# Attention steps ahead of whole convs, and copies of shifted rows on GpSimd, in a two-layer attention kernel

## The edit

Steps of the first three quads are moved so that nearly all stand ahead of a whole conv. The copies of low parts go from VectorE to GpSimd, with a semaphore of their own; a conv's first part now holds all 10 terms of high parts, its second the 5 of low ones. VectorE's copies for the first two convs are spread among the direct units. In the finishing loop direct product 2 is formed ahead of the first product with the convs' heads, and normalisation runs one chunk further ahead. The last quad's copy of the projected weights comes later. The first projection takes all high terms before the low ones. GpSimd clears the padding after its affine chunks.

```diff
...
+DIRECT_COPIES = {1: (0, 0), 3: (0, 1), 5: (1, 0), 7: (1, 1)}
...
-FIRST = 8
+FIRST = 2 * TAPS
...
             steps = []
-            for q in range(QUADS):
-                steps += {5: [("trans", q, 0)], 6: [("trans", q, 1), ("kv", q, 0)], 7: [("kv", q, 1)], 8: [("sel", q, 0)],
-                          9: [("den", q, 0), ("p", q, 0)], 10: [("den", q, 1)]}.get(s - 2 * TY * q, [])
...
-                      3: [("norm", 0, 1), ("high", 0, 0), ("scale", last, 0)],
+                      3: [("norm", 0, 1), ("high", 0, 0), ("scale", last, 0), ("keep", last, 0)],
...
+                    sp.wait_ge(s_pad, (img + 1) * TY * RB * 3)
...
-                        if ty == 1 and q >= 2:
+                        if ty == 2 and q >= 2:
...
+            def shifted_low(pp, n):
+
+                m = n % 2
+                pool.wait_ge(s_ct[m], (pp * (CONVS // 2) + n // 2 + 1) * 32)
+                for low, to in ((32, 0), (64, 96)):
+                    pool.tensor_copy(CT[to:to + 32, m, :, 1, 0:NB * WP],
+                                     CT[low:low + 32, m, :, 1, WP:(NB + 1) * WP]).then_inc(s_ctl, 1)
+                pool.wait_ge(s_ctl, 2 * (pp * CONVS + n) + 2)
...
+                        if s == 0:
+                            shifted_low(pp, 0)
+                        if s % 2 == 0 and s // 2 + 1 < CONVS:
+                            shifted_low(pp, s // 2 + 1)
+
+                    take_q(pp, 4)
                     for c in range(4, NC + 4):
-                        if c < NC:
-                            take_q(pp, c)
+                        if c + 1 < NC:
+                            take_q(pp, c + 1)
...
+                    normal_high(pp, 2)
+                    invert(pp, 3)
+                    if last_pair(img, pair):
+                        rstd(img * 2 + 3)
                     for d in range(NC):
                         if d == 0:
                             for h in range(2):
@@ -893,12 +919,10 @@
                         if d >= 2:
                             act.wait_ge(s_fo, pp * NC + d - 1)
                         act.activation(QAS[:, 0, d % 2, :], attended(d), ACT.Copy).then_inc(s_fah, 1)
-                        if 2 <= d + 1 < NC:
-                            normal_high(pp, d + 1)
                         if 3 <= d + 2 < NC:
-                            invert(pp, d + 2)
-                        if d == 1 and last_pair(img, pair):
-                            rstd(img * 2 + 3)
+                            normal_high(pp, d + 2)
+                        if 4 <= d + 3 < NC:
+                            invert(pp, d + 3)
...
-            def lower_rows(pp, n):
+            def shifted_rows(pp, n, low):
 
                 m = n % 2
+                to = {32: 0, 64: 96}[low]
                 dve.wait_ge(s_ct[m], (pp * (CONVS // 2) + n // 2 + 1) * 32)
-                for h in range(2):
-                    for to, low in ((0, 32), (96, 64)):
-                        V.tensor_copy(CT[to:to + 32, m, :, h, 0:NB * WP],
-                                      CT[low:low + 32, m, :, h, WP:(NB + 1) * WP]).then_inc(s_cth, 1)
+                V.tensor_copy(CT[to:to + 32, m, :, 0, 0:NB * WP],
+                              CT[low:low + 32, m, :, 0, WP:(NB + 1) * WP]).then_inc(s_cth, 1)
...
-                lower_rows(pp, 0)
                 for u in range(DU):
-                    if u == DU - 1:
-                        lower_rows(pp, 1)
                     dve.wait_ge(s_dt, pp * DU + u + 1)
                     if u >= 2:
                         dve.wait_ge(s_dkv, pp * DU + u - 1)
                     V.tensor_scalar(VTb[0:TP, u % 2, :, :, 0:32],
                                     PS[0:TP, DBANK[u % 2] + 1, :].rearrange("p (j g m) -> p j g m", j=4, g=4),
                                     MX[0:TP, 1, 1:2], None, ALU.mult).then_inc(s_dv, 1)
+                    if u in DIRECT_COPIES:
+                        n, j = DIRECT_COPIES[u]
+                        shifted_rows(pp, n, (32, 64)[j])
...
-                        if what == "p":
+                        if what == "p" and q < QUADS - 1 or what == "keep":
...
-                        lower_rows(pp, n + 1)
+                        for low in (32, 64):
+                            shifted_rows(pp, n + 1, low)
...
+                if last:
+                    variance(img * 2 + 3)
                 normal(pp, 2)
+                normal_low(pp, 2)
+                relu_q(pp, 4)
                 dve.wait_ge(s_fah, pp * NC + 1)
                 V.tensor_tensor(QAS[:, 1, 0, :], attended(0), QAS[:, 0, 0, :].bitcast(F32), ALU.subtract).then_inc(s_fal0, 1)
-                if last:
-                    variance(img * 2 + 3)
-                for c in range(1, NC + 3):
-                    d = c - 1
-                    if 4 <= c + 2 < NC:
-                        relu_q(pp, c + 2)
-                    if 2 <= d < NC:
-                        normal_low(pp, d)
-                    if 3 <= d + 1 < NC:
-                        normal(pp, d + 1)
+                for c in range(2, NC + 3):
+                    if 3 <= c + 1 < NC:
+                        normal(pp, c + 1)
                     if last and c == AHEAD_DVE:
                         chunk0(img + 1, 0)
                     d = c - 3
@@ -1206,6 +1227,10 @@
                             xs = rows(X[:, k, :], HB8 * bh, HB8, t)
                             V.scalar_tensor_tensor(out=xs, in0=PS[:, OBANK[d % 3] + k, :].rearrange("p (b w) -> p b w", w=W),
                                                    scalar=VEC[:, 7, k:k + 1], in1=xs, op0=ALU.mult, op1=ALU.add).then_inc(s_fin, 1)
+                    if c + 3 < NC:
+                        relu_q(pp, c + 3)
+                    if 3 <= c + 1 < NC:
+                        normal_low(pp, c + 1)
...
                 if u == 0:
+                    pe.wait_ge(s_pad, (pp // PAIRS + 1) * TY * RB * 3)
                     pe.wait_ge(s_plo, pp * TY * NC + units_of(1))
...
-                    pe.wait_ge(s_lo1, img * NC + 2 * c + 2)
-                    for n in range(RB):
-                        ty, t, _ = unit(n)
-                        i = 0
-                        for k in range(KT):
-                            for a, b in SPLIT:
-                                last = MM_(PS[:, n, c * width:(c + 1) * width].rearrange("p (c b w) -> p c b w", c=2, w=W), W1[:, a, k, ty, :],
-                                           XN[:, 2 * c:2 * c + 2, b, k, :].rearrange("p c (b t w) -> p c b t w", t=RB, w=W)[:, :, :, t, :],
-                                           start=(i == 0), stop=(i == 3 * KT - 1))
-                                i += 1
-                        if c == NC // 4 - 1:
-                            last.then_inc(s_pj, 1)
+                    for b in range(2):
+                        if b == 0:
+                            pe.wait_ge(s_hi1, img * NC + 2 * c + 2)
+                        else:
+                            pe.wait_ge(s_lo1, img * NC + 2 * c + 2)
+                        for n in range(RB):
+                            ty, t, _ = unit(n)
+                            for k in range(KT):
+                                for a in ((0, 1), (0,))[b]:
+                                    last = MM_(PS[:, n, c * width:(c + 1) * width].rearrange("p (c b w) -> p c b w", c=2, w=W),
+                                               W1[:, a, k, ty, :],
+                                               XN[:, 2 * c:2 * c + 2, b, k, :].rearrange("p c (b t w) -> p c b t w", t=RB, w=W)[:, :, :, t, :],
+                                               start=((a, b, k) == (0, 0, 0)), stop=((b, k) == (1, KT - 1)))
+                            if c == NC // 4 - 1 and b == 1:
+                                last.then_inc(s_pj, 1)
...
-                        pe.wait_ge(s_cth, 4 * (pp * CONVS + n) + 2 * ch + 2)
+                        if ch == 0:
+                            pe.wait_ge(s_cth, 2 * (pp * CONVS + n) + 2)
+                        else:
+                            pe.wait_ge(s_ctl, 2 * (pp * CONVS + n) + 2)
...
-                for d in range(NC + 1):
-                    if 3 <= d + 2 < NC:
-                        denominator(pp, d + 2)
-                    if d == 2 and last_pair(img, pair):
-                        pe.wait_ge(s_gvar, img * 2 + 3)
-                    if 2 <= d < NC:
-                        direct(pp, d)
-                    if d >= NC - 1 and last_pair(img, pair):
+                denominator(pp, 3)
+                if last_pair(img, pair):
+                    pe.wait_ge(s_gvar, img * 2 + 3)
+                direct(pp, 2)
+                for e in range(NC):
+                    if e >= NC - 2 and last_pair(img, pair):
                         pe.wait_ge(s_fln, pp * NC + NC - 1)
-                        chunk0(img + 1, d - NC)
-                    e = d - 1
+                        chunk0(img + 1, e + 1 - NC)
                     if e == 0:
                         pe.wait_ge(s_pa, (pp + 1) * QUADS)
```

(53 more changed lines are left out.)

## The program it belongs to

```python
x = x + conv_attention(gn(x), ...)           # layer 0, 4 heads of 32
y = gn(x)                                    # layer 1
qkv = einsum('oc,bchw->bohw', w_qkv, y)      # 768 channels
dw = conv 5x5, padding 2, one filter per channel (qkv)
agg = einsum('goi,bgihw->bgohw', w_pw, dw)   # 96 groups of 8 channels
ms = concat([qkv, agg])                      # 64 heads of 8
q, k, v = relu, relu, plain parts of ms per head
kv = sum over positions of k * [v, 1]
out = (q @ kv)[:-1] / ((q @ kv)[-1] + 1e-15)
x = x + batch_norm(einsum(w_proj, out))
```

## The kernel as it stood

| | |
|---|---|
| time, median of 3 runs | 969.22 us (968.63 to 974.6) |
| profiled execution: its own time, its span | 969.36 us, 967.5 us |
| TensorE matmuls busy | 775.7 us (80%) |
| VectorE busy | 693.6 us (72%) |
| ScalarE busy | 454.7 us (47%) |
| GpSimd busy | 309.1 us (32%) |
| conv matmuls (L1582), 5760 in 48 convs | 183.3 us |
| VectorE copies of shifted rows (L1079), 192 | 160.0 us, mean 0.83 us |
| GpSimd products (L672), 24 | 31.0 us, mean 1.29 us |
| issue to landing of CT's DMA (median) | 4.1 us |

### One profiled run, no edit

The page is one execution under the profiler, slowest core; times in us unless marked ns, Lnnn a source line. Parts: engine busy times, 40 slices in busy tenths (PEclk is TensorE's granted clock), DMA queues, the critical chain, the costliest instruction groups (busy, mean ns, idle before and its releaser), DMA issues.

```text
span 967.5 us, 27077 instructions; the slowest of 8 cores (953.7 to 967.5 us)
## 1 busy us (share of the span) xinstructions
PE 775.7 (80%) x11810; PEld 451.9 (47%) x11810; DVE 693.6 (72%) x1076; ACT 454.7 (47%) x702; POOL 309.1 (32%) x331
## 2 busy tenths in 40 slices
PE   0688775988787998878798988498878799887877
PEld 0366333464344646434455743246434464634445
DVE  5899487658668755788887848765766875567676
ACT  0786574534336442222677748353533644322263
POOL 0769687001114200111487508800111420001142
PEclk9999796989999999999998979699999999999999
DMA  8032510216541022875156000021554102146506
GB/s 267 20 122 69 138 69 0 63 35 139 123 107 46 1 63 57 206 195 120 23 160 212 3 1 1 0 52 41 132 135 108 45 1 56 42 109 154 108 22 174
DMA packets 50469, 82.71 MB, mean 85 GB/s; under 512 B 5296, under 2 KB 33712, under 8 KB 49328
## 3 DMA queue, kind: packets, MB, share of 16 engines
q1 hardware_dynamic: 50352, 80.98, 33.4%
HBM read 31.06 MB, written 13.11 MB: 46 GB/s over the span
## 4 chain that ended last, share of the span: by engine, by line
PE 50%; DVE 19%; issue 10%; DMA 9%; SPq 6%; ACT 4%; POOL 3%; DVEq 0%; ACTq 0%; POOLq 0%
PE PS L1500 11%; PE PS L1582 9%; DMA CT<-QKV 6%; DVE CT L1079 5%; PE PS L1617 4%; PE PS L1684 3%; PE PS L1450 3%; PE PS L1434 3%; PE PS L1524 3%; SPq L498 3%; PE PS L1693 2%; PE PS L1421 2%; PE PS L1387 2%; SPq L526 2%; DMA QA<-OQ 2%
## 5 line engine op out<-in xcount | busy, mean ns | idle before, releaser
L1582 PE MATMUL PS<-CT,CW 64*32 64x512 f16 x5760 | 183.3, 386 | 23.9 <-DVE CT L1079 19.9
L1079 DVE COPY CT<-CT 32x2176 f16<-32x2176 f16 x192 | 160.0, 833 | 22.3 <-DMA CT<-QKV 17.0
L672 POOL TENSOR_TENSOR OQ<-OQ,DN 128x512 f32<-128x512 f32 x24 | 31.0, 1290 | 453.9 <-ACT DN L871 453.9
L1582 PEld LDWEIGHTS PS<-CT,CW 64*32 64x32 f16 x5760 | 80.2, 93 | 101.2 <-issue 50.8
L1500 PE MATMUL PS<-XN,W 128*128 128x512 f16 x528 | 115.3, 379 | 1.9 <-DVE QKV L1089 0.9
L1089 DVE SCALAR_TENSOR_TENSOR QKV<-PS,QKV 128x512 f16<-128x512 f32 x96 | 65.3, 690 | 49.1 <-ACT QKV L838 49.1
L838 ACT ACTIVATE QKV<-PS 128x512 f16<-128x512 f32 x96 | 56.9, 598 | 71.8 <-PE PS L1500 66.8
L1500 PEld LDWEIGHTS PS<-XN,W 128*128 128x128 f16 x528 | 51.2, 98 | 65.2 <-DVE QKV L1089 1.9
L1617 PE MATMUL PS<-QS_SPLIT,PA 128*128 128x512 f32 x192 | 52.0, 410 | 10.6 <-DVE QS_SPLIT L1187 10.6
L1434 PE MATMUL PS<-QS_SPLIT,PD 128*128 128x512 f32 x192 | 55.9, 427 | 4.3 <-DVE QS_SPLIT L1061 4.3
L564 POOL TENSOR_TENSOR CT<-QKV 128x512 f32<-128x512 f16 x32 | 38.7, 1225 | 54.0 <-DVE QS_SPLIT L1061 34.6
(11 more groups left out here) (175 smaller groups left out, 1523.2 us busy)
## 6 DMA issues: line engine op xcount, KB each, us to landing
CT<-QKV SPq DMA_DIRECT2D x96, 289.0 KB, 4.1
XN<-in_x SPq DMA_DIRECT2D x16, 512.0 KB, 6.3
X<-in_x SPq DMA_DIRECT2D x4, 2048.0 KB, 10.0
QA<-OQ SPq DMA_DIRECT2D x64, 128.0 KB, 4.2
out_y<-X SPq DMA_DIRECT2D x16, 512.0 KB, 4.0
CW<-wc_split SPq DMA_DIRECT2D x48, 160.0 KB, 4.1
WPA<-in_wpa SPq DMA_DIRECT2D x16, 128.0 KB, 4.3
wc_split<-CW SPq DMA_DIRECT2D x24, 80.0 KB, 1.8
```

What stands on the lines that cost most here:

```text
L1079: V.tensor_copy(CT[to:to + 32, m, :, h, 0:NB * WP], CT[low:low + 32, m, :, h, WP:(NB + 1) * WP]).then_inc(s_cth, 1)
L1582: last = MM_(PS[32 * g:32 * g + 32, 2 * m + R, :].rearrange("p (b w) -> p b w", w=W), CW[64 * R:64 * R + 64, n % CWR, g % 2, a, dx, :], mv ...
```

## A guess before measuring

Without contention the conv loop falls near TensorE's own work, with GpSimd's copies as the risk. Gains of 11, 8, 4 and 1 us make 24, less 8 for copies VectorE must wait for: 953 us, range 926 to 990.

## Timing with the edit

Slower: a run takes 1.5% more time than it did.

The changed kernel takes 985.95 us, the kernel before 970.48 us beside it (medians of 4 runs each); the ratio is 1.015, with a 95% interval of 1.0105 to 1.0194. Executions in which one die ran at a lower clock than the other count in these two medians, and are left out of all ratios and of the times in the table of the experiments, where the changed kernel so stands at 985.36 us.

What follows compares the result with a forecast made beforehand.

Steps and rivals of the forecast that it cites:

- the price of the meetings: VectorE copies that must wait when they meet GpSimd's work: 8 us discounted from the 24 us of gains.
- a quarter of the gain in the convs: Conv stretches: only a quarter of 1.8 us per loop counted, as engines hold each other up; 24 loops, 11 us.
- The gain of the loop: Two convs sharing a CT buffer: moved steps and fewer VectorE copies cut 12.5 us to about 10.7 without contention.
- The starts: Direct units before the convs: spreading VectorE's copies removes an 11.0 us wait in four places; 8 us counted after contention.
- The finishing loop: Direct product 2 fills half of the 10.6 us that the first product with QA waits for: 4 us.
- the rest at 1: Split first projection, deeper finish pipeline and later memsets: 1 us less together.
- The other side, as named: Convs: GpSimd copies of 3.3 us without overlap make 12 convs about 85 us, not 75; 996 us; slower by over 1%: 0.22.

## Review

### Why the prediction was wrong

It forecast 953 us, 1.7% faster; measured were 985.95 us, 1.5% slower. Stretches and waits below are those of the slowest core of each profile; a conv stretch is the time from the first to the last conv matmul of one of the four pairs.

**Main cause.** GpSimd's copies of the low parts and VectorE's copies of the high parts are released by the same DMA, start together and hold each other up; VectorE's, for which the conv waits, end late. In the changed kernel VectorE's copies took 1.53 us each in place of 0.83, and TensorE waited 51.0 us for them in place of 19.9. With the low copies put back on VectorE and all else as changed the kernel took 955.3 us, so GpSimd's part alone costs 30 us, and the rest of the change gains about 2% (interval 1.3 to 2.9%). With GpSimd only made to wait until the high copies of a conv are done, the kernel took 963.6 us.

**The step that failed: the price of the meetings.** The prediction saw that the two engines hold each other up, from four VectorE copies that took 5.12 us in place of 2.97 when they met GpSimd's products. It then kept a quarter of the gain in the convs, 11 us, and set 8 us against all meetings. Measured, with and without GpSimd's copies: 346.5 against 308.4 us in the four conv stretches, 38.1 us on the slowest core, and 33.2 in the median of the cores. The forecast is near the 955.3 us of the kernel with no copies on GpSimd, as if the meetings cost next to nothing. The four copies that met the products held the right price: two GpSimd operations of about 1.28 us made VectorE's four copies 2.15 us longer, so VectorE lost most of the time that GpSimd worked. By that share, an estimate, a copy of 2 us released at the same moment as two of 0.72 costs 1.7 us; one pair read from the trace took 3.16 us in place of 1.44. TensorE waited for VectorE's copies 32 times in 48 convs, up to 4.3 us.

**The gain of the loop.** A loop is the time from one transfer into a CT buffer to the next, two convs. That moved steps and fewer copies would shorten it from 12.5 to 10.7 us was too much even without meetings. The 12.5 was one loop, shorter than the mean. With the low copies on VectorE the mean loop, two twelfths of a conv stretch, is 12.9 us, against 13.4 in the kernel before. The quarter that was counted, 11 us over 24 loops, is near the 13.7 us found there, by luck: it stood for a large gain mostly eaten by GpSimd, and the gain is small without GpSimd. The placement of the steps was right in direction: with it undone the conv stretches of the changed kernel grew from 346.5 to 363.9 us.

**The clock.** The prediction left it out. The longest wait for VectorE in the changed kernel, and the conv behind it (window, its length, busy us of TensorE's matmuls, weight loads, VectorE, ScalarE and GpSimd, granted clock, share of DMA, GB/s):

```profile
380.50:385.30 4.80, 4.68 (x156) 2.22 (x154) 2.15 (x4) 1.70 (x2) 1.09 (x1) 1.00 0.90 243
385.30:389.70 4.40, 0.13 (x2) 0.00 (x0) 4.30 (x4) 0.00 (x0) 2.90 (x2) 1.00 0.80 178
389.73:393.70 3.97, 3.97 (x81) 1.79 (x81) 1.37 (x2) 0.00 (x0) 3.57 (x2) 0.57 0.57 181
393.70:400.00 6.30, 5.82 (x139) 3.77 (x146) 3.57 (x6) 2.20 (x3) 0.42 (x1) 1.00 0.37 73
```

TensorE stood still for 4.3 us, and in the 4 us of work behind that it was granted 0.57, most of it at 1.2 GHz in place of 2.4: its 80 matmuls took 3.98 us and not 2.38. In the changed kernel's conv stretches TensorE waited six times for 3 us or more ahead of a burst of 60 conv matmuls or more, and all six bursts took 3.98 to 4.47 us for 80 matmuls. Of its 38 bursts of 60 or more behind a wait of under 2 us, 35 took 2.9 us or less, counted for 80. Both kernels in their first two conv stretches, same columns, the changed one first:

```profile
202.80:288.40 85.60, 70.61 (x1832) 37.77 (x1820) 53.94 (x64) 30.04 (x44) 53.75 (x26) 0.92 0.51 111
375.60:464.50 88.90, 71.37 (x1833) 36.86 (x1820) 62.52 (x79) 20.40 (x28) 53.17 (x26) 0.92 0.62 154
```

```profile
208.30:288.80 80.50, 66.81 (x1826) 34.48 (x1822) 55.88 (x87) 30.30 (x45) 7.70 (x6) 0.98 0.55 121
376.50:459.20 82.70, 66.19 (x1827) 33.78 (x1822) 65.65 (x103) 20.53 (x28) 7.69 (x6) 1.00 0.68 169
```

TensorE is granted 0.92 in place of 0.98 and 1.00. Its matmuls are busy 70.6 and 71.4 us for 66.8 and 66.2. Over the four stretches the conv matmuls took 12.8 us more, which is half of the 24.4 us by which the stretches grew: a late start was paid a second time, in slower matmuls.

**The starts.** Spreading VectorE's copies among the direct units was put at 8 us; the four starts (first direct unit to first conv) became 12.6 us shorter. The mechanism was right, the size too small: the wait that it named fell from 11.0 to 4.9 us, and the clock gave the rest. In the starts TensorE's matmuls were busy for 51.3 us before, at a granted clock of 0.80 to 0.89, and for 44.8 us after, at 1.00.

**The finishing loop.** Forming direct product 2 ahead of the first product with the convs' heads was put at 4 us and the rest at 1. The wait of 10.6 us went, as foreseen, but the direct products, which waited 4.3 us before, now wait 14.7 us for X and for their normalised inputs:

```profile
PE PS L1434 <- DVE QS_SPLIT L1061: 4.3, 8, 0.7
```

Three finishing stretches (last conv matmul to the next projection, or to the end) became 2.5, 1.0 and 1.1 us longer. In the remaining one, which is mixed with the next image's first chunks, the last product with the convs' heads starts 4.7 us later behind the convs, while the next projection starts as long behind them as before, 166.9 us. The 10.6 us were turned into a new wait, and the 5 us counted here did not come. This part had no run of its own, so what each of its steps does stays open.

**The other side, as named.** The prediction's case for slower was that GpSimd's length of work would bound the convs, at up to 3.3 us a copy. A copy takes 1.99 us alone, and GpSimd was busy for 53.75 of 85.6 us of a stretch: it had room. That case set a stretch at 85 us in place of 75. The mean stretch was 80.5 us before, as the one loop read was a short one, and 86.6 after: near that case's number by luck, for another reason and with a growth of 6.1 us and not 10.

### What to carry to other kernels

Work moved from VectorE to GpSimd is not off VectorE if both run at the same time: count the length of the GpSimd operation as a delay of VectorE's next fast operation, at the place where it stands in the chain. If both engines wait for the same transfer, let GpSimd wait for VectorE's part first and put the consumers of GpSimd's part last; here that one wait was worth 22 us. Test the parts of a bundle apart: with the placement of the steps undone the changed kernel took 1002.6 us in place of 985.4, and the starts with spread copies were 12.6 us shorter; GpSimd's part hid both.

### What the runs showed of the hardware

The hold-up is between VectorE and GpSimd, in whole instructions, and they need not share a buffer. VectorE's float16 copies of 2176 elements on 32 partitions took 0.72 us, or up to 2.55 us beside a GpSimd copy of 1.99 us; GpSimd's took 1.99 us alone and up to 2.50 beside VectorE; a VectorE product of 128 elements in quite other buffers took up to 2.08 us in place of 0.29. Not every VectorE operation is held up: evictions from PSUM kept their length while GpSimd worked, and the 16 of OV took 1.283 to 1.284 us, one of them, at 389.62 us, beside GpSimd's copies that ran from 390.07.

```profile
L1134 DVE TENSOR_SCALAR DMD<-CO,KS x4: 286/1155/2078, 211.9 to 853.8; 128x128 f32<-128x128 f32 x4
```

The Trainium skill, "SBUF — State Buffer", section "Who interferes with whom", gives this as a pair of ports which the two engines share: an instruction that holds it keeps it to its end and the other engine's is blocked, not slowed. The numbers above agree with it: the longest VectorE copy, 2.55 us, is 1.83 us over 0.72, which is less than one whole GpSimd copy of 1.99.

ScalarE was untouched by either: 96 copies in the same buffer beside GpSimd took 2.012 to 2.020 us. The same section says that TensorE and ScalarE wait for nobody; for ScalarE these copies agree. But ScalarE's copy is 2.8 times as long as VectorE's 0.72 us, so it was no way out: that kernel took 1017.45 us.
